# Bounds from sums of absolute weights, and bias rows made inside the chunks

### Which function is being tuned?

```python
x1 = x + gnn(layernorm(x))       # xw = xn @ gcn_W, rows gathered by edge and summed,
                                 # tanh, gate; xl = xn @ lin_W + lin_b; batch norm
xe = layernorm(x1)[None] * ln_g[:, None] + ln_b[:, None]      # one per expert
h = gelu(einsum('end,edh->enh', xe, W1) + b1[:, None])        # W1 8 x 256 x 1024
y = einsum('enh,ehd->end', h, W2) + b2[:, None]               # W2 8 x 1024 x 256
out = x1 + sum over the top 2 experts of weight * y
```

### Which lines change?

- ScalarE takes sums of absolute values of W1 and W2 in front, 1 MB at a time through four buffers; they replace the maxima that VectorE took (W1 in front, W2 in the chunks). A sum is an upper bound of the maximum, so the scales can be smaller powers of two.
- x is loaded ahead of the weights, its statistics and the maximum of gcn_W are taken before the scales.
- The bias rows are made in the first eight chunks, from the raw halves of W1 that are loaded there for the split; the products with lin_W move from the first eight chunks to the last eight.
- The ten narrow compares of a chunk (128x20 each) become one of 128x200.
- The first eight chunks are written out on all engines, where four of them were a loop.

```diff
-            for e in range(E):
-                sp.dma_start(FIRST[e], W1[e:e + 1, :, :].rearrange("a (k p) h -> p (a k) h", p=P)).then_inc(s_first[e], 16)
-            sp.wait_ge(s_w_bias, 1)
-            sp.wait_ge(s_w1_mx, 1)
-            sp.dma_start(gcnW, gcn_W.rearrange("(k p) n -> p k n", p=P)).then_inc(s_gcnw, 16)
-            sp.wait_ge(s_w_bias, 4)
-            sp.wait_ge(s_w1_mx, 4)
             for i in range(4):
                 sp.dma_start(XIN[:, i * XG:(i + 1) * XG, :],
                              x[i * XG * P:(i + 1) * XG * P, :].rearrange("(t p) d -> p t d", p=P)).then_inc(s_x[i], 16)
             sp.dma_start(XIN[0:LAST, NT - 1, :], x[(NT - 1) * P:N, :]).then_inc(s_xlast, 16)
+            sp.dma_start(gcnW, gcn_W.rearrange("(k p) n -> p k n", p=P)).then_inc(s_gcnw, 16)
+            sp.dma_start(linWv, lin_W.rearrange("(k p) n -> p k n", p=P)).then_inc(s_linw, 16)
+            w2 = [W2[e:e + 1, :, :].rearrange("a (c p) d -> p (a c) d", p=P) for e in range(E)]
+            for n in range(2 * E):
+                if n >= 4:
+                    sp.wait_ge(s_abs, n - 3)
+                raw = SLOTS[n % 4]
+                if n < E:
+                    sp.dma_start(raw.rearrange("p (k h) -> p k h", k=KD),
+                                 W1[n:n + 1, :, :].rearrange("a (k p) h -> p (a k) h", p=P)).then_inc(s_ring[n % 4], 16)
+                else:
+                    sp.dma_start(raw.rearrange("p (c d) -> p c d", c=KH), w2[n - E]).then_inc(s_ring[n % 4], 16)
...
-                if e < E:
-                    if e:
-                        sp.wait_ge(s_w2_mx, e)
-                    sp.dma_start(W2RAW.rearrange("p (c d) -> p c d", c=KH), w2[e]).then_inc(s_w2_pre, 16)
                 for h in range(2):
                     if e:
                         sp.wait_ge(s_w_lo, 2 * (e - 1) + h + 1)
+                        sp.wait_ge(s_wb, min(2 * (e - 1) + h + 1, 2 * E))
...
-            act.wait_ge(s_w_bias, E)
-            for h, bank in enumerate((PA[1], PX)):
-                last = act.activation(brow[:, h * 512:(h + 1) * 512], bank[0:E, :], ACT.Copy)
-            last.then_inc(s_brow, 1)
+            for n in range(2 * E):
+                act.wait_ge(s_ring[n % 4], 16 * (n // 4 + 1))
+                if n < E:
+                    for k in range(KD):
+                        half = SLOTS[n % 4][:, k * H:(k + 1) * H]
+                        last = act.activation(half, half, ACT.Abs, accum_out=asum[:, n * KD + k:n * KD + k + 1])
+                else:
+                    last = act.activation(SLOTS[n % 4], SLOTS[n % 4], ACT.Abs, accum_out=asum[:, E + n:E + n + 1])
+                last.then_inc(s_abs, 1)
...
-                    if not second and j in (10, 11):
-                        h = j - 10
+                    if second and j in (5, 11):
+                        h = (j - 5) // 6
...
-            pe.wait_ge(s_lnb, 1)
-            for e in range(E):
-                pe.wait_ge(s_first[e], 16)
-                for h, bank in enumerate((PA[1], PX)):
-                    for kk in range(KD):
-                        last = pe.matmul(bank[0:E, :], lnbz[:, kk, e * E:(e + 1) * E], FIRST[e][:, kk, h * 512:(h + 1) * 512],
-                                         start=(e == 0 and kk == 0), stop=(e == E - 1 and kk == KD - 1))
-                last.then_inc(s_w_bias, 1)
...
-                if t == ET * 3 // 8:
-                    pe.wait_ge(s_brow, 1)
-                    for c in range(KH):
-                        last = pe.transpose(PA[0][:, c * E:(c + 1) * E], brow[:, c * P:(c + 1) * P], ident[0:E, 0:E])
-                    last.then_inc(s_b1T, 1)
-                if t == ET * 13 // 16:
-                    top(1, wm2)
-                if t == ET * 14 // 16:
-                    spread(1)
+                if t == ET * 7 // 16:
                     pe.wait_ge(s_gmax, 1)
                     pe.transpose(PA[0][0:1, 128:256], wam, ident[:]).then_inc(s_gmax_pe, 1)
-                if t == ET * 15 // 16:
+                if t == ET * 8 // 16:
                     pe.wait_ge(s_gmax, 2)
                     pe.matmul(PA[0][:, 256:257], ones[0:1, :], wamr[0:1, :], start=True, stop=True).then_inc(s_gmax_pe, 1)
+                if t == ET * 13 // 16:
+                    pe.wait_ge(s_w_am, 1)
+                    pe.transpose(PB[0:2 * E, 128:256], wm, ident[:]).then_inc(s_w_amT, 1)
+                if t == ET * 14 // 16:
+                    pe.wait_ge(s_w_amr, 1)
+                    pe.matmul(PB[:, 256:256 + 2 * E], ones[0:2 * E, :], wdiag[0:2 * E, :], start=True, stop=True).then_inc(s_w_bc, 1)
...
+            pe.wait_ge(s_dinv_Tc, 1)
+            pe.wait_ge(s_lnb, 1 + 2 * KD)
...
-                    if isinstance(u, int) and u == E - 1 and j == 9:
-                        top(2, wm2)
-                    if isinstance(u, int) and u == E and j == 1:
-                        spread(2)
-                    if not second and j in (10, 11):
-                        h = j - 10
-                        if h:
-                            pe.wait_ge(s_xlc, e * 2 + 1)
+                    if not second and j in (3, 8):
+                        h = (j - 3) // 5
+                        pe.wait_ge(s_half[h], (e + 1) * 16)
+                        for half in range(2):
+                            r = half * E + e
+                            v = lnbz[:, h, ds(r * (2 * E), 2 * E)]
+                            last = pe.matmul(PB[0:2 * E, :], v, S[:, h * H + half * 512:h * H + (half + 1) * 512],
+                                             start=(isinstance(e, int) and e == 0 and h == 0 and half == 0),
+                                             stop=(isinstance(e, int) and e == E - 1 and h == 1 and half == 1))
+                        last.then_inc(s_wb, 1)
+                    if second and j in (4, 10):
+                        h = (j - 4) // 6
+                        if not (isinstance(e, int) and e == 0 and h == 0):
+                            pe.wait_ge(s_xlc, e * 2 + h)
...
+            pe.wait_ge(s_brow, 1)
+            for c in range(4):
+                last = pe.transpose(PX[:, c * 2 * E:(c + 1) * 2 * E], brow[:, c * P:(c + 1) * P], ident[0:2 * E, 0:2 * E])
+            last.then_inc(s_b1T, 1)
...
-            for e in range(E):
-                dve.wait_ge(s_first[e], 16)
-                last = dve.tensor_reduce(wmx[:, e * KD:(e + 1) * KD], FIRST[e], AX, ALU.max, apply_absolute_value=True)
-                last.then_inc(s_w1_mx, 1)
...
             combine(svx).then_inc(s_mean, 1)
-            powers(1)
-            dve.tensor_scalar(sc1, wp, 2.0 ** -21 / XN_SCALE, None, ALU.mult)
-            dve.tensor_scalar(shs, wi, 2.0 ** 13, None, ALU.mult)
-            dve.tensor_scalar(sc2, wp, 2.0 ** -26, None, ALU.mult)
-            link(dve.tensor_scalar(wi, wi, 2.0 ** 21, None, ALU.mult))
+            dve.wait_ge(s_gcnw, 16)
+            dve.tensor_reduce(wam, gcnF, AX, ALU.max, apply_absolute_value=True).then_inc(s_gmax, 1)
+            dve.wait_ge(s_gmax_pe, 1)
+            dve.tensor_reduce(wamr[0:1, :], PA[0][0:1, 128:256], AX, ALU.max).then_inc(s_gmax, 1)
+            dve.wait_ge(s_abs, 2 * E)
+            for a, c in ((0, CG), (1, CB)):
+                last = dve.tensor_tensor(wmg[:, a * E * KD:(a + 1) * E * KD], asum[:, 0:E * KD], params[:, c:c + E * KD], ALU.mult)
+            link(last)
+            dve.tensor_reduce(wm[:, 0:E], wmg[:, 0:E * KD].rearrange("p (e k) -> p e k", k=KD), AX, ALU.max,
+                              apply_absolute_value=True)
+            dve.tensor_reduce(bmg, wmg[:, E * KD:2 * E * KD].rearrange("p (e k) -> p e k", k=KD), AX, ALU.max,
+                              apply_absolute_value=True)
+            dve.tensor_copy(wm[:, E:2 * E], asum[:, E * KD:E * KD + E])
+            link(dve.tensor_reduce(bmx, params[:, CB1:CB1 + E * KH].rearrange("p (e c) -> p e c", e=E), AX, ALU.max,
+                                   apply_absolute_value=True))
+            link(dve.tensor_tensor(wm[:, 0:E], wm[:, 0:E], bmg, ALU.max))
+            dve.scalar_tensor_tensor(out=wm[:, 0:E], in0=wm[:, 0:E], scalar=float(D), in1=bmx, op0=ALU.mult,
+                                     op1=ALU.max).then_inc(s_w_am, 1)
...
-            def sides(q0, u, q, first=False):
+            def sides(p0, u, first=False):
 
                 if not first:
-                    dve.wait_ge(s_gmm, q0 + ((u - 1) * GATHERED + (q + 1)))
-                for b in range(PAIR):
-                    t = (u * GROUPS + (DENSE + q)) * PAIR + b
-                    last = dve.tensor_scalar(OHG[:, q * PAIR + b, :], iota_c[:, 0:WINDOW],
-                                             dst_rel[:, t:t + 1] if isinstance(t, int) else dst_rel[:, ds(t, 1)], None,
-                                             ALU.is_equal)
-                last.then_inc(s_og, 1)
+                    dve.wait_ge(s_gmm, (p0 + u) * GATHERED)
+                t = u * (GROUPS * PAIR) + DENSE * PAIR
```

(130 more changed lines are left out.)

1 line of the change is left out of this document (removed).

### Where does the old version spend its time?

One profiled execution on the slowest core, in us unless ns is written; L12 is line 12 of the kernel. 1 busy time (PEld: TensorE's weight loads), 2 busy tenths in 40 slices (PEclk: granted clock), 3 DMA queues, 4 the chain that ended last, 5 costly groups with the idle time before them and its releaser, 6 DMA issues.

```text
span 898.8 us, 20545 instructions
## 1 busy us (share of the span) xinstructions
PE 730.1 (81%) x6808; PEld 596.7 (66%) x6809; DVE 589.1 (66%) x1742; ACT 358.7 (40%) x683; POOL 339.0 (38%) x376
## 2 busy tenths in 40 slices
PE   5999698999999788655767119999999999999910
PEld 1399575887777667532367117989999999998810
DVE  7692779999999899569856852444444444444347
ACT  0100355555545444347845004444444444445500
POOL 1000005777677777424000372433334343443110
PEclk9955799999999999968555558999999999999965
DMA  8240027676656877872162001111111111111057
GB/s 321 87 154 3 29 89 242 226 251 218 222 181 190 260 235 239 290 238 100 47 251 83 0 12 36 49 48 47 47 47 47 47 47 47 53 47 44 25 186 265
DMA packets 60831, 113.42 MB, mean 126 GB/s; under 512 B 6836, under 2 KB 39896, under 8 KB 60379
## 3 DMA queue, kind: packets, MB, share of 16 engines
q1 hardware_dynamic: 47542, 76.82, 25.2%
q0 software_dynamic: 13056, 35.67, 12.4%
q10 hardware_dynamic: 164, 0.05, 0.0%
HBM read 87.02 MB, written 25.50 MB: 125 GB/s over the span
## 4 chain that ended last, share of the span: by engine, by line
PE 49%; DVE 30%; issue 9%; DMA 4%; POOL 4%; ACT 2%; DVEq 1%; SPq 0%; ACTq 0%; POOLq 0%
PE ph L1059 17%; PE pa L1076 8%; PE ph L1076 8%; DVE R L1298 6%; DVE R L1297 5%; PE ph L847 5%; DVE A L1318 3%; DVE R L1307 2%; POOL R L571 2%; PE pa L825 2%; PE pb L1012 2%; PE px L825 2%; DMA A<-expert_rows 2%; PE px L1044 2%; PE pa L882 2%
## 5 line engine op out<-in xcount | busy, mean ns | idle before, releaser
L530 POOL DMA_INDIRECT WALL<-message_table,route x160 | 176.8, 1105 | 192.3 <-DMA message_table<-WALL 137.1
L1059 PE MATMUL ph<-A,WALL 128*128 128x256 f16 (+1 forms) x1536 | 189.3, 262 | 2.4 <-ACT A L784 1.3
L797 ACT ACTIVATE A<-ph,params,small 128x256 f32<-128x256 f32 (+1 forms) x256 | 121.8, 533 | 165.7 <-PE ph L1059 165.7
L1670 DVE TENSOR_SCALAR A<-A,small 128x1024 f16<-128x1024 f32 (+1 forms) x64 | 43.2, 686 | 183.3 <-ACT A L797 183.3
L934 PE MATMUL ph<-WALL 128*128 128x160 f16 x1600 | 149.4, 234 | 15.9 <-DVE A L1318 13.2
L1059 PEld LDWEIGHTS ph<-A,WALL 128*128 x1536 | 139.7, 98 | 20.8 <-issue 3.7
L934 PEld LDWEIGHTS ph<-WALL 128*128 128x128 f16 x1600 | 117.9, 98 | 46.2 <-issue 9.7
L601 POOL DMA_INDIRECT expert_rows<-R,route x56 | 55.3, 987 | 171.9 <-DVE R L1656 162.8
L670 ACT ACTIVATE WALL<-pa 128x500 f16<-128x500 f32 x128 | 74.7, 585 | 97.1 <-PE pa L906 97.0
L1298 DVE TENSOR_SCALAR R<-WALL 128x500 f16<-128x500 f16 x256 | 94.4, 369 | 0.0
L1076 PE MATMUL pa<-WALL,A 128*128 x672 | 91.8, 273 | 0.0
(11 more groups left out here) (316 smaller groups left out, 980.4 us busy)
## 6 DMA issues: line engine op xcount, KB each, us to landing
S<-in_L_ffn_W SPq DMA_DIRECT2D x32, 512.0 KB
WALL<-in_L_ffn_W SPq DMA_DIRECT2D x11, 1024.0 KB, 5.3
w_parts<-WALL SPq DMA_DIRECT2D x16, 512.0 KB, 6.0
WALL<-w_parts SPq DMA_DIRECT2D x2, 4096.0 KB, 14.6
WALL<-in_x SPq DMA_DIRECT2D x8, 768.0 KB, 7.4
A<-expert_rows SPq DMA_DIRECT2D x6, 1024.0 KB, 7.6
message_table<-WALL SPq DMA_DIRECT2D x5, 640.0 KB, 3.3
token_table<-R SPq DMA_DIRECT2D x25, 128.0 KB, 1.7
```

What stands on the lines that cost most here:

```text
L530: pool.indirect_dma_start(out=GS[:, r, :], out_offset=None, in_=t_dram[:, :], in_offset=bass.IndirectOffsetOnAxis(ap=src_g[:, u * ROWS_G + ...
L797: last = act.activation(HF[:, c * SLOT_ROWS + h * w:c * SLOT_ROWS + (h + 1) * w], UP[:, c % 4, h * w:(h + 1) * w], ACT.Gelu, bias=params[: ...
L1059: last = pe.matmul(UP[:, c % 4, h * rows:(h + 1) * rows], w[:, ds(e, 1), k, c * P:(c + 1) * P].rearrange("p a h -> p (a h)"), XT16[i][:, v ...
```

### How fast was the old version?

| what | value |
|---|---|
| median of 3 runs | 904.99 us (902.73 to 905.78) |
| profiled execution, its own time | 900.57 us |
| its span | 898.8 us |
| busy: TensorE, VectorE, ScalarE, GpSimd | 730.1, 589.1, 358.7, 339.0 us |
| granted clock of TensorE, 41 to 88 us | 0.55 of full |
| moved by DMA, 0 to 41 us | 223 GB/s on average |
| last mask written (VectorE line 1168) | 32.4 us |
| last bias product (TensorE line 825) | 40.2 us |
| start of the first chunk's weights work on VectorE | 148.9 us |
| gather of the last chunk landed | 380.2 us |

### What was predicted before the run?

It took TensorE's histogram start to set the front and TensorE to become the chunks' limit: 905 - 16 (front) + 2 (chunks) = 891 us, 8 in 10 between 884 and 898; 910 us if the histogram stalled and chunks grew.

### Faster or slower?

The edit saved 1.5% of the run time.

The kernel after takes 890.86 us (median of 4 runs, 889.62 to 891.13), against 904.94 us before: a ratio of 0.9845 with a 95% interval of 0.9826 to 0.9865, or 14.1 us less.

The account below looks back on a forecast made before the run.

Parts of the forecast that it names:

- The histogram starts at about 32 us, at the old pace, and ends at about 80.: Front, TensorE: without bias products ahead, the histogram starts at about 32 us; 416 products at 0.112 us end at about 80.
- The absolute sums end near 60 us, ahead of the product that needs them near 70.: Front, ScalarE: sums over 16 MB loaded through four buffers end near 60 us, before the product needing them near 70.
- The 2.3 us reckoned for 1 MB: Front, ScalarE: absolute sums were claimed to take about 2.3 us for each 1 MB of weights.
- Transposes follow at once, some 16 us earlier.: Front: with the statistics of x under the histogram, transposes follow its end at about 80 us, some 16 us earlier.
- VectorE was the limit, TensorE stood right behind, and becomes it; the relief of VectorE is not paid out.: Chunks: VectorE, 14.97 us busy of 15.5, was the limit; TensorE, at 14.69, becomes it, so VectorE's relief gains nothing.
- The first eight chunks stay near 15.4 us, the last eight go from 14.4 to about 14.8, together some 2 us.: Chunks: first eight stay near 15.4 us, last eight grow from 14.4 to about 14.8, costing some 2 us in all.
- The reckoning took 12.42 us of TensorE's work: Last eight chunks: TensorE had 12.42 us of work in 14.0 before receiving 2.7 us of lin_W products.
- the 0.7 reckoned from 3.4 less 2.7: First eight chunks: TensorE gets 3.4 us of bias products a chunk and hands 2.7 us of lin_W products away.

### Why was the prediction right, and where a term was off?

The main cause of the outcome, 904.9 to 890.9 us: TensorE starts the histogram earlier and nothing sticks out behind it. In the kernel before, the bias products ln_b @ W1 held TensorE until 40.2 us and the histogram began at 41.46; after, it begins at 32.79 and ends at 81.26 instead of 90.85. Then 8.24 us of statistics, which in the kernel before started only at 84.64, held the first transpose back until 96.72; after, it starts at 81.19. The front, up to the first product of the chunks, gained 14.9 us in the first pair of profiles and 15.5 against the mean of three profiles of the kernel before. With 32 products of the old size put back ahead of the histogram and nothing else changed, the histogram started 10.1 us later, the first product of the chunks came 10.1 us later, and the time rose from 890.9 to 900.0 us.

Point by point:

- "The histogram starts at about 32 us, at the old pace, and ends at about 80." It ran from 32.79 to 81.26 us. The pace was read rightly: 20.44 us for 183 products is 0.112 us each. What starts it now is VectorE's last mask.
- "The absolute sums end near 60 us, ahead of the product that needs them near 70." The last ended at 66.9 us and the product came at 71.5: right in kind, with 4.6 us of slack instead of 10. The 2.3 us reckoned for 1 MB came out at 2.5 for W1 (8 MB from 23.4 to 43.7 us) and 2.8 for W2 (44.5 to 66.9). For 1 MB of W2 ScalarE itself took 1.91 us plus an accumulator read of 0.187 us, but mostly waited some 0.95 us for the next load, so these sums ran at the pace of the transfers.
- "Transposes follow at once, some 16 us earlier." 15.5 us in the first pair of profiles: 8.7 from the earlier start, 0.9 from a histogram that takes 48.5 us from its first product to its last instead of 49.4, and 5.9 from the wait that is gone. Moving the statistics alone back behind the row of weight bounds cost 3.05 us (893.91). They then start at 72.1 us, 8.9 ahead of the end of the histogram, and stick out by 3.6; in the kernel before they started only 6.2 us ahead of it and stuck out by 5.9.
- "VectorE was the limit, TensorE stood right behind, and becomes it; the relief of VectorE is not paid out." The second half was shown by runs. With the ten narrow compares of a chunk and a reduction of the old size put back, VectorE was busy 14.34 us of 15 again, each of the first eight chunks still took 15.54 us, and the time was 890.6, unchanged. With the bias products of seven experts cut down, those chunks fell from 15.54 to 13.35 us on average and the time to 874.3 us. The first half, VectorE as the limit, holds from the fifth chunk on, by the trace alone: there TensorE waited 0.5 to 0.7 us in each chunk for VectorE's one-hot rows.
- "The first eight chunks stay near 15.4 us, the last eight go from 14.4 to about 14.8, together some 2 us." This is the step that missed. The last eight had, by the mean of three profiles, 14.35 us each (113.7, 116.2 and 114.4 in all) and have 14.38 now (115.0): nothing lost. The reckoning took 12.42 us of TensorE's work from a window of 14 us that wasn't cut at the chunks' edges. Cut there, TensorE was busy 11.6 to 12.2 us in five of the first seven of them (12.8 and 13.2 in two that ran partly at half clock) and waited 1.3 to 2.8 us between two of them for VectorE's adds; now it is busy 14.27 of 14.5 us and that wait is gone. The new work went into time that had been idle. Why the adds no longer hold TensorE stays open. VectorE's smaller amount of work isn't the reason, since with it put back these chunks took 115.3 us; that its compares now stand in one place instead of five may be, and was not tried. The first eight had not 15.4 but 15.05 (120.4): the first three ran at 14.4 to 14.6 us, with TensorE setting their pace, since VectorE begins the chunks with a lead, and the fifth was the first at VectorE's 15.4. Now TensorE sets the pace of all eight at 15.54. The trade of lin_W for bias products costs it 1.1 us a chunk there (14.4 or 14.5 to 15.54; busy 14.2 or 14.3 to 15.33), not the 0.7 reckoned from 3.4 less 2.7. From the fifth chunk on, VectorE's slowness had already made the old chunks long, so that little of this shows; in the first three all of it does. In all the chunks cost 5.1 us in the first pair of profiles and 3.9 against the mean of three. That VectorE works with a lead at first is read from the trace and was not tried by a run: in the first three chunks of the kernel before TensorE never waited for VectorE, and in the fifth to the eighth it waited four times, once a chunk.

```profile
PE pa L906 <- DVE R L1298: 2.4, 4, 0.7
```

(From the list of waits of the kernel before, 205.1 to 266.8 us: us, times, longest.) That the total fell on the forecast, 891 us against 890.86, is in part luck. By the profiles the front gained 14.9 to 15.5 us instead of 16 and the chunks cost 3.9 to 5.1 instead of 2, which makes a gain of 10 to 11.5 us and a time near 894. The difference of the medians is larger because the 4 runs of the kernel before have a median of 904.94 us and its three profiled executions took 900.57, 902.82 and 903.01.

On the reading of a busy TensorE, the Trainium skill, page "Perfetto Trace Analysis", section "Identifying the Most-Contended Engine", says that the busy share of matmuls is not a good measure of how close TensorE is to the roofline. The case agrees, with a caution: 14.69 us of 15.5 before and 14.80 of 15 after are 95 and 99%, yet TensorE was second in the one and the limit in the other. What told them apart was the list of waits and the run that cut its work.

The price of the bias products could be read from the old place: each product leaves two records there, and four records follow each other in 1.72 us, which is 0.86 us for one product of 512 float32 columns. Four such make 3.4 us a chunk. Cutting them gave back 3.3 us (15.54 to 12.27). A float16 product of 160 columns in the chunks takes 0.83 us for twelve, 0.069 each, both at a granted clock of 1.00. Per column that is 1.68 ns against 0.43, a factor of 3.9. The Trainium skill, page "FP8 and Floating Point Precision", section "TensorE Precision Notes", puts true FP32 at four passes through the array; the trace agrees.

### What carries over to other kernels?

Work that an engine does early because its data is there isn't free if the engine has a longer queue behind it: ask for the first product of the long run, and what it waits for. When one engine is relieved and another given work in the same stretch, add up both, and look also for the third: here GpSimd's gathers were ready to take over at 13.4 us, 14% under the chunk's 15.5. Cut windows at the edges of the repeated piece before busy times are added up. Read the pace at the start of a long run as well as in its middle: the first three chunks ran 0.9 us faster than the ones that were looked at. And where a kernel varies by 5 us from run to run, take two or three profiles before the difference of two is read to the microsecond.

### What did the runs show of the hardware?

The histogram's products, with weights of 128x64 and 50 columns, took the same time at either level of the clock. Windows of the kernel before, from the start of its histogram (columns as above, the granted clock third from last):

```profile
41.50:45.40 3.90, 3.90 (x37) 3.90 (x36) 3.64 (x10) 1.71 (x2) 0.00 (x0) 1.00 0.00 0
46.00:50.00 4.00, 4.00 (x38) 4.00 (x38) 3.92 (x5) 0.00 (x0) 0.00 (x0) 0.50 0.01 4
```

The counts, 37 in 3.9 us at full clock (2.4 GHz) and 38 in 4.0 us at half (1.2 GHz), include products that reach in over an edge. From one start to the next in the trace it is 0.110 us at either level. The granted clock fell at 45.5 us, while TensorE ran these products without idle time, as it had since 41.5. So the level of the clock doesn't set this pace. What does wasn't tried; each weight load reads every 416th element of a row, which is a guess at it.

The granted clock of the kernel after can't be read ahead of 86.9 us. Its windows print 1.00 there, but the trace has no record of the clock before that moment, and the lengths of equal products speak for half. Its timeline:

```profile
82.44 2.08 PE L870 MATMUL pa<-WALL,B 128*128 128x256 f32 x4
...
84.73 1.91 PE L870 MATMUL pa<-WALL,B 128*128 128x256 f32 x4
...
86.87 1.04 PE L870 MATMUL pa<-WALL,B 128*128 128x256 f32 x4
```

The same four products took 2.07 us in the kernel before at a recorded 0.50 (at 97.9 us) and 1.03 at 1.00 (from 100.1). So by these lengths the tile loop ran its first 5.7 us at half clock after the change, and by the record its first 3.4 before. One such set more at half clock costs about 0.9 us, by an estimate from these lengths, and could account for the 0.6 us by which the gain shrinks between the first transpose (15.5) and the first product of the chunks (14.9); no run shows that it does.
